# Attention probabilities made in transposed form by a second score product

**Profile.** The page is one execution under the profiler, slowest core; times in us unless marked ns, Lnnn a source line. Parts: engine busy times, 40 slices in busy tenths (PEclk is TensorE's granted clock), DMA queues, the critical chain, the costliest instruction groups (busy, mean ns, idle before and its releaser), DMA issues.

```text
span 1506.1 us, 32247 instructions
## 1 busy us (share of the span) xinstructions
PE 1359.4 (90%) x10297; PEld 1053.1 (70%) x10298; DVE 875.0 (58%) x1945; ACT 767.0 (51%) x2003; POOL 420.0 (28%) x553
## 2 busy tenths in 40 slices
PE   5989999999989989999999988249899999999997
PEld 3556766766766766766766757238788888888886
DVE  3765665665665665665666662645455555555554
ACT  4776676665666665675666651013233333333332
POOL 2212211221221211211212210133344444444442
PEclk9799999999999999999999999559999999999999
DMA  6112222222222222222222220652624223342221
GB/s 221 64 66 97 76 82 98 78 96 82 78 95 83 77 81 93 77 86 98 78 80 77 79 72 29 271 225 36 247 42 145 42 42 88 101 148 40 38 40 13
DMA packets 50642, 137.85 MB, mean 92 GB/s; under 512 B 10514, under 2 KB 29586, under 8 KB 48882
## 3 DMA queue, kind: packets, MB, share of 16 engines
q0 software_dynamic: 28992, 68.35, 16.9%
q1 hardware_dynamic: 21554, 68.18, 12.3%
HBM read 86.03 MB, written 51.38 MB: 91 GB/s over the span
## 4 chain that ended last, share of the span: by engine, by line
PE 81%; DVE 5%; ACT 4%; issue 4%; DMA 4%; POOL 1%; SPq 0%; POOLq 0%; DVEq 0%; ACTq 0%
PE bank L665 66%; PE bank L831 9%; PE bank L924 4%; ACT probs L1092 3%; DVE nmax L1276 2%; PE bank L916 1%; DMA xg<-hrows,gid 1%; DMA w_rest<-in_w_all 1%; DMA wsplit<-w_rest 1%; POOL hit_v L1536 0%; PE bank L839 0%; ACT w_high L990 0%; DVE probs_t L1290 0%; POOL w_rest L1516 0%; PE bank L779 0%
## 5 line engine op out<-in xcount | busy, mean ns | idle before, releaser
L1092 ACT ACTIVATE probs<-bank,nmax 128x512 f32<-128x512 f32 (+3 forms) x512 | 266.0, 525 | 164.4 <-DVE nmax L1276 163.0
L1276 DVE TENSOR_REDUCE nmax<-bank 128x1 f32<-128x512 f32 (+3 forms) x512 | 227.3, 486 | 201.7 <-PE bank L665 201.3
L1128 ACT ACTIVATE g<-z 128x512 f32<-128x512 f32 x142 | 89.8, 632 | 281.3 <-DVE z L1466 270.0
L831 PE MATMUL bank<-id_f,probs 128*128 128x128 f32 x1280 | 203.1, 290 | 0.4 <-ACT probs_t L1100 0.4
L1516 POOL TENSOR_TENSOR w_rest<-w_rest,w_high 128x512 f32<-128x512 f32 x64 | 81.4, 1271 | 425.5 <-ACT w_high L990 425.5
L665 PE MATMUL bank<-wst,g1t_high 128*128 x568 | 186.0, 409 | 0.9 <-DVE g1t_low L1454 0.9
L831 PEld LDWEIGHTS bank<-id_f,probs 128*128 128x128 f32 x1280 | 137.8, 143 | 45.0 <-issue 24.2
L1558 POOL DMA_INDIRECT out<-y_sb,sid x71 | 114.3, 1610 | 149.7 <-PE bank L916 67.1
L1290 DVE COPY probs_t<-bank 128x128 f32<-128x128 f32 (+3 forms) x320 | 140.1, 454 | 12.6 <-PE bank L831 12.6
L1466 DVE TENSOR_TENSOR z<-bank,b_sb 128x512 f32<-128x512 f32 x142 | 98.2, 692 | 74.3 <-PE bank L665 63.2
L665 PEld LDWEIGHTS bank<-wst,g1t_high 128*128 128x128 f32 x568 | 102.5, 190 | 20.8 <-issue 1.1
(11 more groups left out here) (213 smaller groups left out, 2879.2 us busy)
## 6 DMA issues: line engine op xcount, KB each, us to landing
wst<-wsplit SPq DMA_DIRECT2D x8, 4096.0 KB, 12.6
w_rest<-in_w_all POOLq DMA_DIRECT2D x64, 256.0 KB, 3.1
wsplit<-w_high POOLq DMA_DIRECT2D x64, 256.0 KB, 2.3
wsplit<-w_rest POOLq DMA_DIRECT2D x64, 256.0 KB, 2.6
hrows<-h_sb SPq DMA_DIRECT2D x8, 528.0 KB, 3.0
x_in<-in_xT SPq DMA_DIRECT2D x8, 512.0 KB, 3.5
wb_raw<-in_lora_wb SPq DMA_DIRECT2D x8, 512.0 KB, 3.5
x_res<-in_xT SPq DMA_DIRECT2D x8, 512.0 KB, 4.5
```

The costliest lines, as they stand in the source:

```text
L831: ins = nc.tensor.transpose(at(n, rd)[:, kb * P:(kb + 1) * P], probs[:, t % 4, kb * P:(kb + 1) * P], id_f[:, :])
L1092: taken(nc.scalar.activation(probs[:, s % 4, 0:(i + 1) * P], at(n, rd)[:, 0:(i + 1) * P], ACT.Exp, bias=nmax[:, s % 8:s % 8 + 1], accum_ou ...
L1128: nc.scalar.activation(g[:, :], z[:, :], ACT.Gelu).then_inc(s_g, 1)
L1276: V.tensor_reduce(nmax[:, s % 8:s % 8 + 1], at(n, rd)[:, 0:(s // HEADS + 1) * P], AX.X, ALU.max, negate=True).then_inc(s_max, 1)
```

**Old kernel.**

| | us |
|---|---|
| median of 3 runs | 1510.2 (1505.05 to 1514.26) |
| the profiled execution's own time | 1507.66 |
| its span | 1506.1 |
| TensorE busy, whole span | 1359.4 (90%) |
| DVE busy | 875.0 (58%) |
| ACT busy | 767.0 (51%) |
| GpSimd busy | 420.0 (28%) |

**Reference program.**

```python
# x: (8, 512, 256); 16 heads of 16; 8 experts, 2 of them per token
x = x + attn(cond(x))             # cond: a 256x256 product per batch, by subject
h = cond2(x)                      # 256 -> 1024 -> 256 with a low-rank part per batch
x = x + ffn(h)                    # gated: the 2 best of 8 experts, three layers each

def attn(x):
    Q, K, V = heads(W_Q), heads(W_K), heads(W_V)
    scores = einsum('bhqd,bhkd->bhqk', Q, K) / D_HEAD ** 0.5 + causal
    probs = softmax(scores, axis=-1)
    return einsum('bhqk,bhkd->bhqd', probs, V) ... @ W_o
```

**Change tried.**

- The scores are computed as before, by pairs of heads and in three chunks of query tiles, but only their negated maxima are kept. These are split into two parts, put into spare rows of the queries by a product with the identity (`m`) and two copies on ACT; the spare rows of the keys hold ones.
- A second score product (`st`) has the keys on partitions and the maxima already subtracted. ACT takes exp of it straight into `probs_t`. GpSimd sets the blocks' upper triangle to zero (`affine_select`).
- The values have columns of ones beside them, so that the products with them give the sums too. Per half of the heads, the sums are transposed (`nn`), inverted on DVE, repeated, transposed back (`nr`) and multiplied in.
- The products with the values take all columns of a key block at once, four heads side by side.
- The weights' pieces: five in a round's steps, each over two pairs (loaded in one, split in the next), three in the next round's opening and first steps.
- More fillers may stand in one step; x_res and x1t share a buffer, and some buffers move.

```diff
+SCORE_CHUNKS = ((3,), (2, 0), (1,))
+KEY_CHUNKS = ((0,), (3, 1), (2,))
+M_LAG, ST_LAG, PV_LAG, NORM_LAG, SCALE_LAG = 4, 5, 12, 20, 21
+STEPS = NORM_LAG + 2 + 6 * (QUADS - 2)
+def work_at(step):
+    return (chunk_at(step), chunk_at(step - ST_LAG), every(step - M_LAG, CHUNKS, PAIRS),
+            every(step - PV_LAG, 2 * CHUNKS, QUADS), every(step - NORM_LAG, 4 * CHUNKS, KD),
+            every(step - SCALE_LAG, 4 * CHUNKS, KD))
+FILL_COUNTS = [2] * 5 + [1] * 7 + [0] + [1] * 5 + [0, 1, 0, 1, 1, 1, 0] + [2] * 5 + [0, 1, 0, 1]
+CAST_STEPS = {9: 0, 15: 1, 21: 2, 27: 3, 32: 4}
+CASTS_AFTER = {("x1t", 1): 5, ("hid", 0): 6}
+CAST_EARLY = {1: 7}
...
 # TensorE
-                    for t in ts:
-                        n = ("t", t)
-                        vacant(pe, n, rd, [("s", t)])
-                        for kb in range(t // HEADS + 1):
-                            ins = nc.tensor.transpose(at(n, rd)[:, kb * P:(kb + 1) * P],
-                                                      probs[:, t % 4, kb * P:(kb + 1) * P], id_f[:, :])
...
+                    if late is not None:
+                        g, u = late
+                        if u == 0:
+                            drained(pe, ("m", g), rd)
+                        for half in range(2):
+                            vacant(pe, ("st", g, u, half), rd)
+                        for c, (kb, cols) in enumerate(key_tiles(u)):
+                            for half in range(2):
+                                n, r = ("st", g, u, half), STRIP * half
+                                ins = mm(at(n, rd)[:, cols], k_sb[r:r + STRIP, g, kb * P:(kb + 1) * P],
+                                         q_sb[r:r + STRIP, g, kb * P:S], start=True, stop=True, skip_group_check=True)
+                                if c == len(KEY_CHUNKS[u]) - 1:
+                                    done(ins, n, rd)
+                    if m is not None:
+                        n = ("m", m)
+                        vacant(pe, n, rd)
+                        pe.wait_ge(s_msplit, b * PAIRS + m + 1)
+                        for i in range(TB):
+                            ins = mm(at(n, rd)[:, i * P:(i + 1) * P], mm_sb[:, 2 * i:2 * i + P], id_r[:, :],
+                                     start=True, stop=True)
                         done(ins, n, rd)
...
+                    if quad is not None:
+                        n = ("pv", quad)
+                        vacant(pe, n, rd, [("v", t2) for t2 in range(TB // 2)] if quad == 0 else ())
+                        pe.wait_ge(s_pmask, 2 * (b * PAIRS + 2 * (quad + 1)))
+                        for kb in range(TB):
+                            for c in range(4):
+                                h = 4 * quad + c
+                                values = v_sb[:, kb, quad // 2, c, quad % 2:quad % 2 + 2, :]
+                                first = PT_AT[kb]
+                                ins = mm(at(n, rd)[PART * c:PART * (c + 1), kb * P:S],
+                                         values.rearrange("p a d -> p (a d)"),
+                                         probs_t[:, h % PT_SLOTS, first:first + S - kb * P],
+                                         start=(kb == 0), stop=(kb == TB - 1))
+                        done(ins, n, rd)
...
 # ACT
-                        taken(nc.scalar.activation(probs[:, s % 4, 0:(i + 1) * P], at(n, rd)[:, 0:(i + 1) * P], ACT.Exp,
-                                                   bias=nmax[:, s % 8:s % 8 + 1], accum_out=rsum[:, i % 2, place_of(h):place_of(h) + 1]),
...
+                            taken(nc.scalar.activation(probs_t[:, (2 * g + half) % PT_SLOTS, S * u:S * u + width],
+                                                       at(n, rd)[:, 0:width], ACT.Exp), n, rd)
+                    if m is not None:
+                        n = ("m", m)
+                        filled(act, n, rd)
+                        for half in range(2):
+                            rows = slice(STRIP * half + M_ROW, STRIP * half + M_ROW + 2)
+                            ins = nc.scalar.copy(q_sb[rows, m, :], at(n, rd)[rows, :])
+                        taken(ins, n, rd)
...
 # GpSimd
+            def allowed(rd, g, u, tiles):
+                drained(pool, ("st", g, u, 1), rd)
+                at_0, at_1 = (PT_AT[kb] // P for kb in tiles)
+                for half in range(2):
+                    blocks = probs_t[:, (2 * g + half) % PT_SLOTS, :].rearrange("p (n c) -> p n c", c=P)
+                    diag = blocks[:, at_0:at_1 + 1:at_1 - at_0, :]
+                    ins = nc.gpsimd.affine_select(diag, diag, [[0, 2], [1, P]], ALU.is_ge, 0.0, base=0,
+                                                  channel_multiplier=-1)
+                ins.then_inc(s_pmask, 1)
...
+            for b in range(B):
+                rd = Round(b)
+                for g in range(PAIRS):
+                    allowed(rd, g, 1, (0, 3))
+                    if g % 2 == 0:
+                        load_piece(b, g // 2)
+                    else:
+                        split_piece(b, g // 2)
+                    allowed(rd, g, 2, (1, 2))
+                for piece in range(IN_STEPS, W_PIECES):
+                    load_piece(b, piece)
+                    split_piece(b, piece)
```

More of the change, by code:

```diff
@@ L64 @@
 PV_BANK = 6
[L65 to L87, removed]
+PAIRS = HEADS // 2
@@ new lines, with chunk_at, every @@
+QUADS = PAIRS // 2
+SCORE_CHUNKS = ((3,), (2, 0), (1,))
+KEY_CHUNKS = ((0,), (3, 1), (2,))
+CHUNKS = len(SCORE_CHUNKS)
+PT_AT = {0: 0, 3: S, 1: S + P, 2: 2 * S}
+PT_COLS = 2 * S + 2 * P
+M_ROW = 32
+MM_COLS = P + 2 * TB
+M_LAG, ST_LAG, PV_LAG, NORM_LAG, SCALE_LAG = 4, 5, 12, 20, 21
+STEPS = NORM_LAG + 2 + 6 * (QUADS - 2)
+def chunk_at(n):
+    return divmod(n, CHUNKS) if 0 <= n < PAIRS * CHUNKS else None
+def every(n, period, count):
+    return n // period if n % period == 0 and 0 <= n < period * count else None
@@ new lines, with fillers_at @@
+FILL_COUNTS = [2] * 5 + [1] * 7 + [0] + [1] * 5 + [0, 1, 0, 1, 1, 1, 0] + [2] * 5 + [0, 1, 0, 1]
+LORA_STEPS = {29: (0, 1), 30: (1, 2), 31: (2, 3), 32: (3, 4), 33: (4, 6)}
+LOW_STEPS = {30: (0, 1), 32: (1, 2), 33: (2, 4)}
+IN_STEPS = PAIRS // 2
+CAST_STEPS = {9: 0, 15: 1, 21: 2, 27: 3, 32: 4}
+CASTS_AFTER = {("x1t", 1): 5, ("hid", 0): 6}
+CAST_EARLY = {1: 7}
+def fillers_at(step, feeds, leads):
+    first = sum(FILL_COUNTS[:step])
+    return [(name, piece) for name, piece in FILLERS[first:first + FILL_COUNTS[step]]
+            if (leads if name[0] == "next" else feeds)]
@@ L151, in psum_plan @@
     for step in range(STEPS):
-        ss, ts, pvs, _, rt, _ = units_at(step) if attends else ((), (), (), None, None, None)
-        for s in ss:
-            take(("s", s), "score")
-        for t in ts:
[L156 to L164, removed]
+        score, late, m, quad, norm, scale = work_at(step) if attends else (None,) * 6
+        for half in range(2) if score is not None else ():
+            take(("s", *score, half), "score")
+        for half in range(2) if late is not None else ():
+            take(("st", *late, half), "st")
+        if m is not None:
+            take(("m", m), "score")
+        if norm is not None:
+            take(("nn", norm), "score")
+        if scale is not None:
+            take(("nr", scale), "score")
+        for name, piece in fillers_at(step, feeds, leads):
+            if piece == 0 and name[0] != "softmax":
+                take(name, "filler")
+        if quad is not None:
+            take(("pv", quad), "pv")
     return plan, uses
-assert len(FILLERS) == STEPS
+assert len(FILL_COUNTS) == STEPS and len(FILLERS) == sum(FILL_COUNTS)
 class Round:
@@ L264, in build_kernel @@
         sel_sb = sb("sel_sb", [P, 4, P], F32R, part_a)
[L265 to L269, removed]
+        rinv = sb("rinv", [P, S // (2 * DH), 2], F32, part_a)
+        nmax = sb("nmax", [P, 2, 2, TB], F32, part_a)
         ot_sb = sb("ot_sb", [P, KD, S], F32, part_a)
+        with ExitStack() as shared:
+            ht_sb = sb("ht_sb", [P, KD, S], F32, shared)
         x_high = sb("x_high", [P, KD, S], F32R, part_a)
+        with ExitStack() as shared:
+            sums = sb("sums", [P, S], F32, shared)
+            rrep = sb("rrep", [P, S], F32, shared)
         x_low = sb("x_low", [P, KD, S], F32R, part_a)
@@ L302, in build_kernel @@
             sel_f = sb("sel_f", [P, 4, P], F32, shared)
+        with ExitStack() as shared:
+            wb_top = sb("wb_top", [COPIES * RANK, F], F32R, shared)
         hid_low = sb("hid_low", [P, KF, S], F32R, part_a)
@@ L347, in build_kernel @@
             ntile = sb("ntile", [P, NE], F32, route)
-            sums = sb("sums", [P, NE, NE], F32, route)
+            below = sb("below", [P, NE, NE], F32, route)
             tbase = sb("tbase", [P, NE + 1], F32, route)
@@ L501, in base_piece, with query_tiles, key_tiles, m_parts @@
             return tuple(w[:, rows, :].rearrange("p j d -> p (j d)") for w in (wf_high, wf_low, wf_raw))
-        def on_act(t):
```

(166 more changed lines are left out.)

199 lines of the change are left out of this document (75 added, 124 removed).

**After the run.** The kernel now needs 2.5% less time.

The changed kernel takes 1472.9 us (median of 4 runs, 1469.97 to 1478.41) against 1511.7 of before (4 runs): a ratio of 0.9749, with a 95% interval of 0.971 to 0.9788. That is 38 us faster; 90 were forecast. The profiled execution's span fell from 1506.1 to 1471.8 us.

A forecast was written before the change was run, and what follows sets the result against it. The prediction took TensorE's work to bound the eight batch rounds: -203 + 75 + 28 + 10 - 10 = -100 us, with 10 us given back for waits, to 1420 us, range 1375 to 1480.

The forecast's parts named there:

- The change takes out the transposes, 203 us: TensorE, batch rounds: removing the 1280 transposes of the probabilities was to take away 203 us.
- 10 us back for waits: Each pair's longer chain between engines: 10 us of the gain was to be lost to waits.
- The two new links that the prediction named as a danger: Each pair's chain: copy into the query rows and GpSimd's triangle cut, the cut in line with weight splits, 1.27 us each.
- the prediction's strongest objection: Chain doesn't fit its lags: TensorE waits 3 us in each of 64 pairs, 192 us, about 1600 us; slower 0.09.
- TensorE sets the pace: Eight batch rounds: TensorE busy 106.6 of 115 us a round, DVE and ACT about 70, GpSimd 23.
- second scores: TensorE: second score products, keys stationary and queries moving, were to add 75 us, with 108 as upper bound.
- products of the maxima: TensorE: 256 products of 128 columns bringing the maxima into the queries were to add 28 us.
- transposes of the sums: TensorE: the sums' transposes were to grow by 64 of 159 ns, adding 10 us.
- the products with the values: TensorE: same columns in 512 instructions instead of 2560, out of 98 us; credited with saving 10 us.

**Why the gain was 38 us and not 90.**

The main cause: the transposes that went were worth less than their row of the page said. The prediction took 203 us of TensorE's work for them; by the time from each product's start to the next one's they had taken 151. In all, the exchange took 60 us of work off TensorE where the prediction had counted on 100, and TensorE's idle time rose by 25 us where it had allowed 10; 34 us were left of the profiled span, 38 of the median. What follows speaks of the first of the eight batch rounds and of the seven later ones, in which the whole gain lies.

- "The change takes out the transposes, 203 us": this is the step that failed. 203 us was the busy time of their group on the page, 159 ns each, and it counts each group's tail, in which the next product already runs. By the time from start to start they took 151 us. With all of them issued twice in the kernel before, the group's busy time rose by 135 us and the kernel's time by 105. The Trainium skill says in "Perfetto Trace Analysis" (section Identifying the Most-Contended Engine) that matmul busy time is a poor measure of how close TensorE is to its limit, because matmuls are pipelined; this trace agrees that they overlap, with 290 ns for the mean of a transpose and 105 ns from one start to the next in a row of six.
- "10 us back for waits": this term was too small as well, with 25 us more idle time. The two new links that the prediction named as a danger do cost: without ACT's copies of the maxima and GpSimd's triangle cut the kernel took 1435.9 us, 37 less than the changed one, and the seven rounds lost 17 us without the copies alone and 16 without the cut alone. That is about twice the wait that the profile names for each (7.5 and 8.3 us), and far from the 192 us of waits that the prediction's strongest objection had put down. With the copies, the other half lies in later starts of the scores; with the cut, in DVE's repeated inverses, slowed where they meet GpSimd's weight splits, and in 14 us more at the lower of TensorE's two clock levels (1.2 GHz). The largest new wait, 20.5 us for the evictions of the interleaved cond2 layers, stayed in all of these runs and is no link of the chain; why it came is open.
- "TensorE sets the pace": right for the changed kernel, and one-sided for the kernel before. With the second score products issued twice the changed kernel took 44.5 us more, nearly all of it as TensorE's busy time. In the kernel before, 1280 transposes more cost 105 us, but with 768 of the 1280 left out only 13 us were saved: in the seven rounds the wait for ACT's exponential grew from 9 to 25 us, TensorE's idle time by 27, and its time at the lower clock level from 20 to 42 us. In the changed kernel TensorE's wait for an exponential is down to 3.5 us; that this is why its lighter TensorE shows in the time at all is argued, not shown.
- The added work was sized well: second scores 75 forecast and 77 by start to start, products of the maxima 28 and 34, transposes of the sums 10 and 9.5, the products with the values -10 and -10. For the last the prediction set 512 instructions against the page's 2560; by the page's count there are 1024. Not foreseen were 25 us less for the first scores and their masks; that this comes from the larger groups in which they now stand was not tested.
- The first round is 4.2 us longer though TensorE has less to do there. From 20 us on its granted clock is 0.75 against 0.87. This was not tried.

**What to carry to other kernels.**

Price work on TensorE by the time from its start to the next product's start, in the place where it stands, not by its group's busy time; the busy times of groups don't add up. Adding work to the engine that sets the pace cost most of that price here (102 us for 120 of doubled transposes, 34 for 36 of doubled scores, in seven rounds), but taking work away pays only as far as the next chain stands behind it and the clock holds: 60 us of transposes taken out gave 17. Ask for that chain's wait before crediting the whole. The two links taken out of the chain were each worth about twice the wait that the profile named for them. Look for the rest in the starts of the products around the wait, in other engines that the link slows or shifts, and in the granted clock.

**What the hardware showed beyond that.**

The first round has no cond2 layers of a batch before it to fill its steps, and the two clock levels (1.2 and 2.4 GHz) show there. The rows are the first round without its first 20 us: stretch, its length, busy PE, PEld, DVE, ACT, POOL, granted clock, DMA share, GB/s; first the kernel before, then after.

```profile
20.00:124.60 104.60, 89.98 (x759) 58.16 (x758) 69.66 (x152) 72.27 (x207) 23.87 (x33) 0.87 0.26 89
```

```profile
20.00:128.80 108.80, 86.88 (x499) 48.91 (x497) 59.51 (x127) 60.11 (x117) 29.95 (x56) 0.75 0.16 57
```

TensorE was busy for 86% of the stretch before and for 80% after, and the mean granted clock fell from 0.87 to 0.75: with less work on TensorE the stretch ran at a lower clock. The Trainium skill puts it so in "TensorE: Matmul & The Clock Gate" (Part 1): the default state is throttled, and activity releases the throttle. These two rows agree in direction. So do the seven later rounds of the kernel before: with its transposes doubled they had 13.7 us at the lower level, as it was 20.5, with 512 of the 1280 left 41.9.

ACT's copy of 2 rows of 512 elements took 577 ns in the mean, and ACT's relu of 128 rows of 512 (`hid_high`, L1085) 598: 64 times fewer rows saved 21 ns.
